# Mixing the third quarter's expert rows on TensorE, and combining the first half's rows two token tiles per turn

## What was changed

Tiles 16 to 23 are now mixed by TensorE with gate matrices, as tiles 24 to 31 were before, so ScalarE makes 64 gate matrices and not 32 (one in each of turns 30 to 61) and scales no rows of these tiles. TensorE mixes chunks 8 to 13 after the turns, then comes the wait, the idle products, and chunks 14 and 15. The combinations of tiles 0 to 15 start on ScalarE in turn 57 and go two tiles per turn from turn 66 on; VectorE follows one turn behind.

```diff
--- before.py
+++ after.py
@@ -1194,7 +1194,7 @@
             si = sm("si", [P, NF], I32)
             unread = sm("unread", [P, 240])
             p_br = sem("m_p_br")
-            gated = sm("gated", [P, NT // 4, 2, P])
+            gated = sm("gated", [P, NT // 2, 2, P])
             pT = pb(moe, "pTm", [P, 2, 256])
             pX = pb(moe, "pXm", [P, 2, 256])
             pA = [pb(moe, f"pAm{k}", [P, FC, FT]) for k in range(FC)]
@@ -1215,7 +1215,11 @@
             pairs_half, pairs_third, pairs_last = rows_over(h_all, NT // 2), rows_over(padt, NT // 4), rows_over(w1_all, NT // 4)
             LOOPS = 1
             FETCH = 64
-            FROM = 58
+            FROM, DENSE = 57, 66
+
+            def half_by(j):
+                return max(0, min(j - FROM, DENSE - FROM) + 2 * max(0, j - DENSE))
+
             EG = 4
             RANKED = 9
             PAD_AT = RANKED + 2
@@ -1259,16 +1263,17 @@
 
             def gate_matrix(e, m):
                 n, k = m // 2, m % 2
-                t = 3 * NT // 4 + n
+                t = NT // 2 + n
                 e.activation(gated[:, n, k, :], ident[:, :], ACT.Copy, scale=gates[:, k, t:t + 1]).then_inc(a_gt, 1)
 
             def mixed(e, c):
                 e.wait_ge(d_ld[c], 16)
-                e.wait_ge(a_gt, 2 * TC * (c - LAST + 1))
+                e.wait_ge(a_gt, 2 * TC * (c - HALF + 1))
                 for n in range(TC):
-                    m = (c - LAST) * TC + n
-                    e.matmul(pZ[c - LAST][:, n, :], gated[:, m, 0, :], pairs_last[:, m, D:], start=n == 0, stop=False, skip_group_check=True)
-                    mm = e.matmul(pZ[c - LAST][:, n, :], gated[:, m, 1, :], pairs_last[:, m, 0:D], start=False, stop=n == TC - 1, skip_group_check=True)
+                    m = (c - HALF) * TC + n
+                    rows_ = pairs(NT // 2 + m)
+                    e.matmul(pZ[c - HALF][:, n, :], gated[:, m, 0, :], rows_[:, 0, D:], start=n == 0, stop=False, skip_group_check=True)
+                    mm = e.matmul(pZ[c - HALF][:, n, :], gated[:, m, 1, :], rows_[:, 0, 0:D], start=False, stop=n == TC - 1, skip_group_check=True)
                 mm.then_inc(t_z, 1)
 
             def idle_products(e, n):
@@ -1277,8 +1282,8 @@
                     e.matmul(pSc[:, 0, 0:P], ident[:, :], ident[:, :], start=True, stop=True)
 
             def scaled(e, c):
-                e.wait_ge(t_z, c - LAST + 1)
-                e.tensor_tensor(pairs(c * TC, TC)[:, :, 0:D], pZ[c - LAST], gate_of_rows(c), ALU.mult).then_inc(v_gb, 1)
+                e.wait_ge(t_z, c - HALF + 1)
+                e.tensor_tensor(pairs(c * TC, TC)[:, :, 0:D], pZ[c - HALF], gate_of_rows(c), ALU.mult).then_inc(v_gb, 1)
 
             def added(e, c):
                 mine = pairs(c * TC, TC)[:, :, 0:D]
@@ -1787,14 +1792,12 @@
                         e.activation(m12[:, 1, :], gates[:, 1, :], ACT.Exp).then_inc(a_ex, 1)
                     if j == GATED:
                         e.wait_ge(v_gw, 1)
-                    if GATED <= j < GATED + NT // 2:
+                    if GATED <= j < GATED + NT:
                         gate_matrix(e, j - GATED)
-                    if j >= FROM:
-                        weighted_first(e, j - FROM)
+                    for n in range(half_by(j), min(half_by(j + 1), HALF * TC)):
+                        weighted_first(e, n)
 
                 tiles(e, NF, R, 0, relu, head=1, last=LOOPS)
-                for n in range(NF - FROM, LAST * TC):
-                    weighted_first(e, n)
 
             def route_vector(e):
                 for count in (v_w, v_ix, v_tg, v_y):
@@ -1986,8 +1989,8 @@
                         result(i, u - 1)
                     if j == CHOSEN:
                         weights_of_choices()
-                    if j > FROM:
-                        finished(j - FROM - 1)
+                    for n in range(half_by(j - 1), min(half_by(j), HALF * TC)):
+                        finished(n)
 
                 def finished(n):
                     combined(e, n)
@@ -1995,12 +1998,10 @@
                         added(e, n // TC)
 
                 tiles(e, NF, R, ROWS_BY + 1, turn, head=1, last=LOOPS)
-                for n in range(NF - FROM - 1, LAST * TC):
-                    finished(n)
-                for c in range(LAST, NCH + 1):
+                for c in range(HALF, NCH + 1):
                     if c < NCH:
                         scaled(e, c)
-                    if c > LAST:
+                    if c > HALF:
                         added(e, c - 1)
 
             def route_tensor(e):
@@ -2083,7 +2084,7 @@
 
                 tiles(e, NF, R, ROWS_BY + 1, turn, head=1, last=LOOPS)
                 e.wait_ge(v_y.sem, (NF // 2) + RP)
-                for c in range(LAST, EIGHTH):
+                for c in range(HALF, EIGHTH):
                     mixed(e, c)
                 landed(e, NF)
                 idle_products(e, 12)
```

## What the kernel has to compute

```python
score = relu(xf @ rw1 + rb1) @ rw2 + rb2
_, topi = top_k(score, 2)
gate = softmax(where(mask_of(topi), score, -inf))
for e in range(8):
    y = relu(xf @ W1[e] + b1[e]) @ W2[e] + b2[e]
    out = out + gate[:, e:e + 1] * y
x = x + gb * out
```

## Baseline

| | us |
|---|---|
| median of 3 runs | 500.73 (500.12 to 501.65) |
| profiled execution | 500.45, span 498.7 |
| busy over the span: TensorE, VectorE, ScalarE, GpSimd | 429.0, 367.9, 343.4, 333.9 |
| busy from 420 to 440 us: TensorE, VectorE, ScalarE | 17.34, 7.48, 10.80 |
| busy from 480 to 490 us: TensorE, VectorE, ScalarE | 5.99, 7.26, 4.33 |
| last bias addition of VectorE on expert results | begins at 484.18 |
| granted TensorE clock over the span | 0.979 |

### Profiler output for the unedited kernel

One profiled execution on the slowest core, in us unless ns is written; L12 is line 12 of the kernel. 1 busy time (PEld: TensorE's weight loads), 2 busy tenths in 40 slices (PEclk: granted clock), 3 DMA queues, 4 the chain that ended last, 5 costly groups with the idle time before them and its releaser, 6 DMA issues.

```text
span 498.7 us, 15753 instructions
## 1 busy us (share of the span) xinstructions
PE 429.0 (86%) x5247; PEld 334.4 (67%) x5247; DVE 367.9 (74%) x1047; ACT 343.4 (69%) x1513; POOL 333.9 (67%) x490
## 2 busy tenths in 40 slices
PE   6998888898888888898889996879898888988985
PEld 5565666666666666666655443878787887877975
DVE  6767999999999999999956755654667434333777
ACT  3677999999999999999966652534443655544760
POOL 7984855554678677886753888666676666656551
PEclk9999999999999999999989998789999999999999
DMA  8461000000000130030060113133332222218435
GB/s 227 116 185 49 14 12 12 13 12 14 13 13 13 18 114 11 12 94 15 8 197 7 49 59 89 47 99 102 92 96 78 72 81 73 78 50 258 145 124 164
DMA packets 61514, 36.48 MB, mean 73 GB/s; under 512 B 25806, under 2 KB 57334, under 8 KB 61306
## 3 DMA queue, kind: packets, MB, share of 16 engines
q1 hardware_dynamic: 54682, 25.24, 19.5%
q0 software_dynamic: 4352, 9.45, 5.3%
q10 hardware_dynamic: 2400, 0.79, 0.6%
HBM read 20.56 MB, written 14.88 MB: 71 GB/s over the span
## 4 chain that ended last, share of the span: by engine, by line
DVE 27%; ACT 22%; issue 19%; PE 18%; another core or an unknown queue 7%; POOL 2%; DVEq 2%; DMA 1%; POOLq 0%; ACTq 0%; SPq 0%
ACT pr L1034 22%; DVE nmax L1101 8%; DVE w1t L1896 5%; PE pAm L2038 4%; PE pAm L1509 3%; PE pScm L2046 2%; DVE oT L947 2%; PE pSpm L2046 1%; DVE hgT L1901 1%; DVE si L1904 1%; PE pV L761 1%; PE pm L767 1%; PE pQ L754 1%; DVE stat L1359 1%
## 5 line engine op out<-in xcount | busy, mean ns | idle before, releaser
L1034 ACT ACTIVATE pr<-pS,nmax 128x136 f32<-128x136 f32 x512 | 184.9, 380 | 13.5 <-DVE nmax L1101 13.2
L1780 ACT ACTIVATE act<-pAm,w1t 128x128 f32<-128x128 f32 x288 | 80.9, 382 | 82.6 <-remote 60.2
L1034 ACT ACTIVATION_READ_ACCUMULATOR pr<-pS,nmax 128x1 f32 x512 | 108.6, 212 | 0.0
L1698 POOL DMA_INDIRECT y_scr<-ys,si x72 | 71.1, 987 | 42.4 <-remote 17.5
L1063 PE MATMUL pS<-kT,qbd 64*128 64x136 f32 x1024 | 93.8, 302 | 1.5 <-ACT pr L1034 1.2
L1101 DVE TENSOR_REDUCE nmax<-pS 128x4 f32<-128x544 f32 x128 | 87.6, 684 | 2.1 <-PE pS L1067 1.4
L1109 DVE STREAM_TRANSPOSE prT<-pr 128x640 f32<-128x640 f32 x96 | 81.1, 845 | 8.7 <-ACT pr L1034 0.2
L2038 PE MATMUL pAm<-hgT,w1t 128*128 128x128 f32 x576 | 80.0, 283 | 7.5 <-DVE w1t L1896 5.4
L1663 POOL DMA_INDIRECT xs<-h_all,pos_i x64 | 64.9, 1014 | 26.3 <-issue 10.9
L2038 PEld LDWEIGHTS pAm<-hgT,w1t 128*128 128x128 f32 x576 | 72.5, 197 | 13.1 <-issue 7.8
L1063 PEld LDWEIGHTS pS<-kT,qbd 64*128 64x128 f32 x1024 | 68.3, 186 | 14.5 <-ACT pr L1034 1.1
(11 more groups left out here) (297 smaller groups left out, 680.4 us busy)
## 6 DMA issues: line engine op xcount, KB each, us to landing
hg<-xs SPq DMA_DIRECT2D x72, 72.0 KB
vbd<-v_scr SPq DMA_DIRECT2D x132, 16.0 KB, 1.8
v_scr<-h_all SPq DMA_DIRECT2D x8, 256.0 KB, 2.4
h_all<-y_scr SPq DMA_DIRECT2D x8, 256.0 KB
x_all<-in_L_attn_x SPq DMA_DIRECT2D x3, 512.0 KB, 6.2
w_all<-in_L_ffn_W SPq DMA_DIRECT2D x2, 768.0 KB, 5.3
w_all<-in_L_ffn_W SPq DMA_DIRECT2D x3, 512.0 KB, 5.9
y_scr<-ys,si POOLq DMA_INDIRECT x72
```

The costliest lines, as they stand in the source:

```text
L1034: e.activation(pr[:, n, to:to + SPAN], scored(j, gi)[:, lo:lo + SPAN], ACT.Exp, bias=nmax[:, k:k + 1], scale=-1.0, accum_out=rs[u][:, k:k ...
L1698: e.indirect_dma_start(out=y_scr, out_offset=bass.IndirectOffsetOnAxis(ap=si[:, j:j + 1].bitcast(U32), axis=0), in_=ys[j % R // 2][:, j % ...
L1780: e.activation(ac(u)[:, k, :], pU[u % W][:, k, :], ACT.Relu, bias=w1t[u // 2 % 4][:, u % 2, FF + D + k:FF + D + k + 1]).then_inc(a_up.sem, 1)
```

## A guess before measuring

Transfers were taken to set the end. TensorE's 484.2 + 3.6 + 4 x 0.9 = 491.4, then idle products to about 494.2 instead of 493.08, moved it 1.1 us: 501.7 us expected, between 499.6 and 503.5.

## Measured

The edit hardly moved the run time (+0.44%).

The changed kernel takes 504.24 us against 502.07 us for the kernel before, medians of 17 runs each beside one another. The ratio is 1.0044, 95% interval 1.0025 to 1.0063: slower by about 2.2 us. The kernel before, 500.73 us in the three runs that the prediction started from, lies 1.3 us higher in the longer series. The profiled execution took 504.47 us, with a span of 502.7.

The account below looks back on a forecast made before the run.

Parts of the forecast that it names:

- the change empties VectorE's queue and lets the last bias addition come 0.5 us sooner: VectorE before the last expert result: eight tiles lose a combination, so its bias addition at 484.18 comes perhaps 0.5 us sooner.
- the denser combinations only bring stores forward: First half's combinations: their earlier stores may shift waits by some tenths of a us either way.
- TensorE's queue of six chunks plus idle products: TensorE after the turns: six chunks to 491.4, idle products to about 494.2, past 493.08; the end moves by 1.1 us.
- the low clock falls on the first two mixed chunks: TensorE's first two of six chunks: granted clock 0.50, 3.6 us together, the other four 0.9 us each.
- the strongest way to be slower: TensorE's mixing: low clock holds for two more chunks, 1.8 us more, time 503.5 us; no chance of its own given.
- the sixteen extra gate matrices are free: ScalarE in the turns: extra matrices fall where it was busy 10.8 us of 20, so should cost nothing.
- the direction is slower: Whole kernel: 501.7 us expected; chance 0.35 of slower by over 0.3%, 0.48 within 0.3%, 0.17 faster by over 0.3%.

## Review

### Why it is slower, and why the prediction fell short

The main cause is the order of VectorE's work in the last turns. The change combines the first half's rows (token tiles 0 to 15) two tiles per turn, and this puts seven operations, 3.0 us without a gap, between VectorE's last two bias additions on expert results, where there were four and 1.8 us. VectorE takes its work in order, so the last bias addition begins 2.2 to 3.1 us after TensorE's product for it in the two traces of the changed kernel, where it was 0.94 us in the kernel before. TensorE begins its final mixing only then, and since the change it has six chunks (of two tiles each) and the twelve idle products, which nobody reads, to do before the last two chunks. Late start and long queue together run past the landing of the last rows, by 0.8 us in one trace and 2.4 us in the other. With VectorE's work on the tiles 13 to 15 alone moved behind the last bias addition, the kernel took 499.59 us, a ratio of 1.0008 (0.9985 to 1.0032) to the kernel before, against 501.74 us and 1.0063 (1.0039 to 1.0087) for the changed kernel on the same chip. That is 2.15 us for an order of seven operations. Part of it may be TensorE's clock: over the whole span the granted clock was 0.980 in the mean of these twelve runs and 0.978 in the ten of the changed kernel. One fall of 3.4 us to half clock makes 0.0034 of that mean and costs 1.3 to 1.6 us where nothing hides it, so by this estimate up to about 1 us of the 2.15 could come from there. Also, 0.84 us of the difference between the medians (499.59 against 498.75) is left with the tiles moved back; its interval holds no change.

The Trainium skill says the same of the order (page "PSUM — Partial Sum Buffer", section "Engine vs sequencer instructions"): the queues of ScalarE, VectorE and GpSimd are strictly first in, first out. The traces agree: the finished product waited from 480.28 to 482.46 behind combinations that nobody needed yet.

Point by point:

- **That the change empties VectorE's queue and lets the last bias addition come 0.5 us sooner, and that the denser combinations only bring stores forward: wrong, and the step that failed.** The bias addition began 2.2 to 3.1 us after its product and not 0.94, so it came 1.2 to 2.1 us later against its product and not 0.5 us sooner. The prediction counted the eight tiles that VectorE loses, but these stood behind the last bias addition. The tiles that are combined sooner stand before it, and their cost there was put at nothing. It would have shown on paper: in the last turns TensorE has no first products left to do and finishes a pair of turns in about 1.8 us, while VectorE's work between two bias additions is three to four tiles, 3.0 us or more.
- **That TensorE's queue of six chunks plus idle products ends behind the landing of the last rows: right in kind.** The traces of the changed kernel show it, and without the idle products the kernel took 498.45 us, a ratio of 1.0000 (0.9971 to 1.0029), with the bias addition as late as in the changed kernel. The queue was priced at 1.1 us by itself; with the third quarter on TensorE but the combinations left at one per turn, the ratio was 0.9989 (0.9968 to 1.0010), no loss seen, though its trace has the idle products end 1.5 us behind the landing. In the medians of these runs the queue cost time only in company with the late start.
- **The sum of the two.** From the start of the last bias addition, the rows of the last fetch are there after about 7.9 us in the changed kernel and 9.7 us with the three tiles moved back, since the late bias addition moves the last scatter only by 0.35 us: it starts 5.48 us after the bias addition before the last, and 5.13 with the tiles moved back. TensorE's queue needs 8.3 us at full clock and 9.9 us with half clock in it, and 0.5 us for the bias addition. At full clock the 8.8 us fit into 9.7 and not into 7.9. With half clock they would be 10.4 and fit into neither; the trace with the tiles moved back had no half clock there, which is luck of that execution.
- **That the low clock falls on the first two mixed chunks, or, as the strongest way to be slower, on two more: its place was wrong, its cost right in one trace.** One trace of the changed kernel had no low clock behind the turns, and its six chunks took 5.5 us. The other had it from the second chunk to the start of the fourth, about two chunks' work, and its six chunks took 7.1 us, against 7.2 in the prediction. It lasted 3.4 us wherever it fell, so no trace had it over four chunks.
- **That the sixteen extra gate matrices are free: right.** Made without being read, they gave 0.9999 (0.9975 to 1.0024).
- **That the direction is slower: right, but the change was forecast at 1.0 us and measured at 2.2 and 3.0 us.** The prediction gave slower by over 0.3% a chance of 0.35, and its sum reached this side without the step that mattered. The forecast time also started from a median of three runs that lay 1.3 us below that of 17.

What stays open: the distance from the bias addition before the last to the end is 16.3 us in the trace of the kernel before, 17.2 and 18.8 in those of the changed one, 16.2 with the three tiles moved back. But it is 17.2 with the extra gate matrices alone, whose order is that of the kernel before, 16.8 without the idle products, 17.6 with only the third quarter moved to TensorE and 18.0 with only the combinations at two tiles per turn, so single traces do not rank the kernels as their medians do. One trace of each kernel isn't enough to say how the 2 to 3 us split between the later last scatter, about 0.4 us, and the queue in a typical execution. The combinations at two tiles per turn alone, with the third quarter left on VectorE, gave 1.0021 (0.9997 to 1.0045), which settles neither whether they cost anything without the longer queue nor whether they cost all of it. Against their costing all of it stands only the kernel without idle products, which starts as late and gave 1.0000 (0.9971 to 1.0029).

### What to carry to other kernels

When work is pulled forward on an engine that takes it in order, ask what of the critical chain stands behind it there; the time at which the last producer is free matters more than how much the engine has to do in all. Work that was taken off such an engine could not bring the critical step forward here, as it stood behind that step. And fixed filler on an engine, here twelve products sized to a wait, becomes a cost when other work fills that wait: re-size it whenever the work before it changes.

### What the runs showed of the hardware that was not expected

The granted TensorE clock falls from 1.00 to 0.50 for some 3.4 us behind the turns in six of the eight traces, but not at one place: over the first mixed chunks in the kernel before, with only the third quarter moved to TensorE and without idle products, inside the idle products with the gate matrices alone (4.27 us for 24 records and not 2.92) and with only the combinations at two tiles per turn (4.54 us), over about two of the six chunks in the second trace of the changed kernel, and nowhere in its first trace and in that with three tiles moved back. In each case in which it fell, TensorE had idled shortly before, for 1.35 to 3.4 us in one piece, but it idled 3.55 us in a trace without a fall as well. Work of TensorE on which the fall lands takes 1.3 to 1.6 us longer. Whether it reaches the end depends on the slack at that place.
